# Two heads in one 32-row block of the context tile: contexts of eight heads in a row, half the context transposes and copies

**Trace summary.** How to read it: one execution, slowest core, us unless ns; L and a number is a source line. 1 busy time by engine, 2 the same in 40 slices (tenths; PEclk the granted TensorE clock), 3 DMA queues, 4 the chain that set the end, 5 groups by cost and what they waited for, 6 DMA issues and landing times.

```text
span 262.7 us, 5939 instructions
## 1 busy us (share of the span) xinstructions
PE 224.4 (85%) x1867; PEld 173.0 (66%) x1896; DVE 205.4 (78%) x912; ACT 188.0 (72%) x408; POOL 84.0 (32%) x112
## 2 busy tenths in 40 slices
PE   0507459969988999999999999999999999998991
PEld 0306247756766777777777777787777768866871
DVE  3783528767998699869887988799879897964896
ACT  2420508758878987988798889878987877687580
POOL 3627205022603440362027112801280250010572
PEclk9999957979999999999999999999999999999998
DMA  4993998799589969977997799679977960000005
GB/s 127 327 262 81 220 329 268 170 303 332 151 178 303 335 186 214 348 228 204 214 335 236 192 240 343 211 183 246 341 220 181 297 204 0 2 2 2 0 17 143
DMA packets 55602, 53.68 MB, mean 204 GB/s; under 512 B 4546, under 2 KB 53987, under 8 KB 54564
## 3 DMA queue, kind: packets, MB, share of 16 engines
q1 hardware_dynamic: 54956, 52.53, 71.4%
q10 hardware_dynamic: 616, 0.79, 1.2%
HBM read 45.97 MB, written 7.34 MB: 203 GB/s over the span
## 4 chain that ended last, share of the span: by engine, by line
PE 58%; issue 15%; DVE 8%; DMA 6%; POOL 6%; SPq 5%; ACT 1%; DVEq 0%; POOLq 0%; ACTq 0%
PE bank L910 20%; PE bank L981 10%; PE bank L953 9%; PE bank L1034 6%; PE bank L950 4%; PE bank L1049 4%; SPq L216 3%; POOL F L339 3%; DMA qstack<-qparts_dram 3%; DMA x_sb<-in_x 2%; DMA qparts_dram<-parts 2%; DVE F L736 1%; PE bank L1059 1%; DVE x_sb L872 1%; POOL rstd L349 1%
## 5 line engine op out<-in xcount | busy, mean ns | idle before, releaser
L736 DVE CUSTOM_DVE_ANT_0 F<-bank,F 128x256 f32<-128x256 f32 x256 | 96.8, 419 | 36.0 <-PE bank L953 35.8
L504 ACT ACTIVATE PT<-bank 128x512 f32<-128x512 f32 x128 | 73.1, 589 | 23.2 <-PE bank L910 22.3
L910 PE MATMUL bank<-idf,F 128*128 128x128 f32 x512 | 79.1, 278 | 0.7 <-ACT PT L504 0.7
L910 PEld LDWEIGHTS bank<-idf,F 128*128 128x128 f32 x512 | 61.5, 144 | 4.5 <-issue 2.4
L514 ACT ACTIVATE F<-F,mx 128x256 f32<-128x256 f32 x128 | 57.8, 502 | 8.0 <-DVE mx L736 7.4
L953 PE MATMUL bank<-kstack,qstack 72*128 72x256 bf16 x256 | 51.2, 282 | 3.4 <-DMA kstack<-kparts_dram 1.5
L748 DVE TENSOR_SCALAR F<-F,mx 128x256 f32<-128x256 f32 x128 | 42.1, 371 | 0.0
L339 POOL TENSOR_TENSOR F<-F,maskb 128x512 f32<-128x512 f32 x32 | 37.2, 1172 | 3.2 <-DMA F<-in_fside 3.1
L953 PEld LDWEIGHTS bank<-kstack,qstack 72*128 72x128 bf16 x256 | 25.9, 102 | 16.2 <-issue 2.1
L950 PE MATMUL bank<-maskb,idb 128*128 128x512 bf16 x67 | 27.2, 406 | 10.0 <-DMA qstack<-qparts_dram 9.6
L347 POOL TENSOR_SCALAR rstd<-mv 128x2 f32<-128x2 f32 (+2 forms) x16 | 3.6, 226 | 100.4 <-DVE mv L792 88.0
(11 more groups left out here) (127 smaller groups left out, 309.0 us busy)
## 6 DMA issues: line engine op xcount, KB each, us to landing
F<-in_fside SPq DMA_DIRECT2D x32, 1024.0 KB, 11.8
kparts_dram<-parts SPq DMA_DIRECT2D x24, 192.0 KB, 2.5
kstack<-kparts_dram SPq DMA_DIRECT2D x7, 576.0 KB
qstack<-qparts_dram SPq DMA_DIRECT2D x21, 192.0 KB
qparts_dram<-parts SPq DMA_DIRECT2D x7, 192.0 KB, 3.0
x_sb<-in_x SPq DMA_DIRECT2D x8, 128.0 KB, 6.6
out<-x_sb SPq DMA_DIRECT2D x3, 256.0 KB, 2.3
mask_sb<-in_mask SPq DMA_DIRECT2D x8, 64.0 KB, 9.5
```

The lines of the kernel that those rows point to most:

```text
L504: nc.scalar.activation(PT[:, k % NPT, :, :], ZB[k % 2][:, :].rearrange("p (t q) -> p t q", t=QT), ACT.Exp, scale=(-1.0 if center_engine(h) ...
L736: last = nc.vector.tensor_tensor_reduce(out=F[:, r, h % G, t, :], in0=SB[h % 2][:, t * S:(t + 1) * S], in1=F[:, r, h % G, t, :], scale=1.0 ...
L910: return mm(dst, src, idf[:, :], start=start, stop=stop, is_transpose=True)
```

**Old kernel.**

- time, median of 3 runs (lowest to highest): 267.44 us (262.36 to 269.38)
- the profiled execution: 264.47 us, span 262.7 us
- TensorE matmul (PE), busy: 224.4 us, 85% of the span
- TensorE weight load (PEld), busy: 173.0 us, 66%
- VectorE (DVE), busy: 205.4 us, 78%
- ScalarE (ACT), busy: 188.0 us, 72%
- GpSimd (POOL), busy: 84.0 us, 32%
- mean granted TensorE clock: 0.97 of full speed

**Task.**

```python
emb = silu(sin_emb(timestep)) @ W_ada + b_ada
scale, shift = split(emb[:, None, :], 2, axis=-1)
x = ln(src) * (1.0 + scale) + shift
q, k, v = heads(x @ Wq + bq), heads(x @ Wk + bk), heads(x @ Wv + bv)   # 16 heads of 8
scores = einsum('bhqd,bhkd->bhqk', q / sqrt(HEAD_DIM), k) + attention_bias
scores = where(src_mask, -inf, scores)
probs = softmax(scores, axis=-1)
ctx = einsum('bhqk,bhkd->bhqd', probs, v)
x = x + (ctx.reshape(B, S, D) @ Wo + bo)
h = ln(x) * g2 + beta2
x = x + gelu2(h @ W1 + b1) @ W2 + b2
# then: down-projection, gelu, expert, up-projection, residual, layer norm
```

**Change tried.** Two heads now share a 32-row block of the context tile: heads s and s+4 of a group of eight. The value tile keeps its 32 columns for each head, with the values in columns 16 to 23 and the one in column 24; the matmul of the first head of a pair takes 32 columns that begin at column 16 of its own block, that of the second takes its block from column 0, and both add into the same PSUM block. So one bank holds a whole item: one copy to `ctxA` for each item where there were two, four transposes where there were eight, and one bank of turned context where there were two. The context matmuls keep their number and size, but run for eight heads in a row, in slots 5 and 13 (the last item's last eight heads in two halves). The ring of exponentials grows from 8 heads to 12. The denominators are fixed with one VectorE instruction where there were two; the division stays at two, each over half the heads. The row maxima are stored in the new order of the heads.

```diff
-    NPT = 8
+    NPT = 12
-        vaug = sb("vaug", [P, 2, QT, H, 32])
+        vaug = sb("vaug", [P, 2 * QT * H + 1, 32])
-        ctxA = sb("ctxA", [P, NG, S])
+        ctxA = sb("ctxA", [P, NG // 2, S])
-        def turned_ctx_banks(c):
-            return SB if c == B - 1 else (MB, MC)
+        def turned_ctx_bank(c):
+            return SB[0] if c == B - 1 else MB
+        def place(h):
+            return h // (2 * G) * 2 * G + 2 * (h % G) + h % (2 * G) // G
...
         def using(n, h):
-            s = H * n + h - LAG - (G - 1) - 2
-            return (s // H, s % H // G) if 0 <= s < B * H and s % G == 0 else None
+            s = H * n + h - LAG - (2 * G - 1) - 2
+            return (s // H, s % H // (2 * G)) if 0 <= s < B * H and s % (2 * G) == 0 else None
...
-            def ctxA_out(c, j):
-                act.wait_ge(sm["ctx_done"], NG * c + 2 * (j + 1))
+            def ctxA_out(c):
+                act.wait_ge(sm["ctx_done"], NG * (c + 1))
                 if c >= 1:
                     act.wait_ge(sm["tc_done"], 2 * c)
-                nc.scalar.activation(ctxA[:, 2 * j:2 * j + 2, :],
-                                     CB[:, :].rearrange("p (g q) -> p g q", g=2), ACT.Copy
+                nc.scalar.activation(ctxA[:, :, :], CB[:, :].rearrange("p (g q) -> p g q", g=2), ACT.Copy
                                      ).then_inc(sm["ctxA_ready"], 1)
...
-                    if w is not None and w[1] % 2 == 1:
-                        ctxA_out(w[0], w[1] // 2)
+                    if w is not None and w[1] == 1:
+                        ctxA_out(w[0])
...
-                for t in range(QT):
-                    last = nc.vector.tensor_tensor(out=csum[:, t, :], in0=tb[t][:, :, HD],
-                                                   in1=nanfix[:, c % 2, t, :], op=ALU.add)
-                last.then_inc(sm["rsum_fixed"], 1)
+                tb = turned_ctx_bank(c)[:, :].rearrange("p (k e) -> p k e", e=2 * HD)
+                sums = csum[:, :, :].rearrange("p t h -> p (t h)")
+                nc.vector.tensor_tensor(out=sums, in0=tb[:, :, HD],
+                                        in1=nanfix[:, c % 2, :, :].rearrange("p t h -> p (t h)"), op=ALU.add
+                                        ).then_inc(sm["rsum_fixed"], 1)
...
-                for t in range(QT):
+                for r in range(2):
                     last = nc.vector.tensor_tensor(
-                        out=ctxn[:, t, :].rearrange("p (h d) -> p h d", h=H), in0=tb[t][:, :, 0:HD],
-                        in1=csum[:, t, :].unsqueeze(2).to_broadcast([P, H, HD]), op=ALU.mult)
+                        out=ctxn[:, :, :].rearrange("p t (g r j d) -> p (t g) r j d", g=2, r=2, j=G)[:, :, r, :, :],
+                        in0=tb.rearrange("p (k j r) e -> p k j r e", j=G, r=2)[:, :, :, r, 0:HD],
+                        in1=sums.rearrange("p (k j r) -> p k j r", j=G, r=2)[:, :, :, r].unsqueeze(3)
+                        .to_broadcast([P, 2 * QT, G, HD]), op=ALU.mult)
...
-            def context(c, g):
-                pe.wait_ge(sm["probs_ready"], H * c + G * (g + 1))
-                if g == 0:
+            def values(c, kt, h):
+                at = ((c % 2 * QT + kt) * H + h) * 32 + 2 * HD * (1 - h % (2 * G) // G)
+                return vaug[:, :, :].rearrange("p k e -> p (k e)")[:, at:at + 32]
+            def context_half(c, g, r):
+                first = G * (2 * g + r)
+                pe.wait_ge(sm["probs_ready"], H * c + first + G)
+                if first == 0:
                     pe.wait_ge(sm["v_ready"], c + 1)
-                if g % 2 == 0 and NG * c + g >= 2:
-                    pe.wait_ge(sm["ctxA_ready"], (NG * c + g) // 2)
+                    if c >= 1:
+                        pe.wait_ge(sm["ctxA_ready"], c)
                 for kt in range(QT):
                     for j in range(G):
-                        h = G * g + j
-                        last = mm(CB[32 * j:32 * j + 32, (g % 2) * S:(g % 2 + 1) * S],
-                                  vaug[:, c % 2, kt, h, :], PT[:, (H * c + h) % NPT, kt, :],
-                                  start=(kt == 0), stop=(kt == QT - 1))
+                        s = first + j
+                        last = mm(CB[32 * j:32 * j + 32, g * S:(g + 1) * S],
+                                  values(c, kt, s), PT[:, (H * c + s) % NPT, kt, :],
+                                  start=(r == 0 and kt == 0), stop=(r == 1 and kt == QT - 1))
                 last.then_inc(sm["ctx_done"], 1)
+            def context(c, g):
+                if (c, g) != (B - 1, 1):
+                    context_half(c, g, 0)
+                context_half(c, g, 1)
             def turn_ctx(c):
-                pe.wait_ge(sm["ctxA_ready"], 2 * (c + 1))
+                pe.wait_ge(sm["ctxA_ready"], c + 1)
...
-                    for g in range(NG):
-                        last = turn(turned_ctx_banks(c)[t][:, g * P:(g + 1) * P], ctxA[:, g, t * P:(t + 1) * P])
+                    for g in range(2):
+                        last = turn(turned_ctx_bank(c)[:, (2 * t + g) * P:(2 * t + g + 1) * P],
+                                    ctxA[:, g, t * P:(t + 1) * P])
...
             drain = {(0, 13): [(adapter_weights, 0), (adapter_weights, 1)],
+                     (B, 1): [(context_half, z, 1, 0)],
```

More of the change, by code:

```diff
@@ L306, in _ @@
             pool.memset(exponent[:, :], -0.5).then_inc(sm["exponent_set"], 1)
-            pool.memset(vaug[:, :, :, :, :], 0.0).then_inc(sm["ones_set"], 1)
+            pool.memset(vaug[:, :, :], 0.0).then_inc(sm["ones_set"], 1)
             pool.wait_ge(sm["ones_set"], 1)
-            pool.memset(vaug[:, :, :, :, HD:HD + 1], 1.0).then_inc(sm["ones_set"], 1)
+            pool.memset(vaug[:, 0:2 * QT * H, 3 * HD:3 * HD + 1], 1.0).then_inc(sm["ones_set"], 1)
             def nan_fix(n):
@@ L513, in center @@
                     z = F[:, r, h % G, t, :]
-                    last = nc.scalar.activation(z, z, ACT.Identity, bias=mx[:, n % 2, t, h:h + 1], scale=-1.0)
+                    last = nc.scalar.activation(z, z, ACT.Identity, bias=mx[:, n % 2, t, place(h):place(h) + 1],
+                                                scale=-1.0)
                 last.then_inc(sm["act_centered"], 1)
-            def ctxA_out(c, j):
-                act.wait_ge(sm["ctx_done"], NG * c + 2 * (j + 1))
+            def ctxA_out(c):
+                act.wait_ge(sm["ctx_done"], NG * (c + 1))
                 if c >= 1:
                     act.wait_ge(sm["tc_done"], 2 * c)
-                nc.scalar.activation(ctxA[:, 2 * j:2 * j + 2, :],
-                                     CB[:, :].rearrange("p (g q) -> p g q", g=2), ACT.Copy
+                nc.scalar.activation(ctxA[:, :, :], CB[:, :].rearrange("p (g q) -> p g q", g=2), ACT.Copy
                                      ).then_inc(sm["ctxA_ready"], 1)
@@ L738, in scores @@
                         scale=1.0, scalar=-3.4e38, op0=ALU.add, op1=ALU.max,
-                        accum_out=mx[:, n % 2, t, h:h + 1])
+                        accum_out=mx[:, n % 2, t, place(h):place(h) + 1])
                 last.then_inc(sm["scores_read"], 1)
@@ L747, in center @@
                     z = F[:, r, h % G, t, :]
-                    last = nc.vector.tensor_scalar(z, z, mx[:, n % 2, t, h:h + 1], None, ALU.subtract)
+                    last = nc.vector.tensor_scalar(z, z, mx[:, n % 2, t, place(h):place(h) + 1], None, ALU.subtract)
                 last.then_inc(sm["vec_centered"], 1)
@@ L758, in v_out @@
                     last = nc.vector.tensor_tensor(
-                        out=vaug[:, b % 2, t, :, 0:HD],
+                        out=vaug[:, (b % 2 * QT + t) * H:(b % 2 * QT + t + 1) * H, 2 * HD:3 * HD],
                         in0=MA[:, t * D:(t + 1) * D].rearrange("p (h d) -> p h d", h=H),
@@ L769, in norm_ctx @@
                     dve.wait_ge(sm["tc2_done"], c)
-                tb = [bank[:, :].rearrange("p (h e) -> p h e", h=H) for bank in turned_ctx_banks(c)]
-                for t in range(QT):
-                    last = nc.vector.tensor_tensor(out=csum[:, t, :], in0=tb[t][:, :, HD],
-                                                   in1=nanfix[:, c % 2, t, :], op=ALU.add)
-                last.then_inc(sm["rsum_fixed"], 1)
+                tb = turned_ctx_bank(c)[:, :].rearrange("p (k e) -> p k e", e=2 * HD)
[3 more added lines that the diff above has]
+                                        ).then_inc(sm["rsum_fixed"], 1)
                 dve.wait_ge(sm["rsum_fixed"], c + 1)
@@ L1101, in up_project @@
                 if b == z:
-                    pe.wait_ge(sm["ctxA_ready"], 2 * B)
+                    pe.wait_ge(sm["ctxA_ready"], B)
                 pe.wait_ge(sm["ghid_ready"], b + 1)
```

**Forecast.** TensorE was taken to set the pace, with VectorE holding slots 6 to 10; +3.6 us and some +1 us, less 1 to 1.5 us given back, summed to about +3 us, 270.3; expected 270.0 us, range 264.0 to 273.5.

**After the run.** Run time went up by 1.3%.

The changed kernel takes 267.15 us (median of 4 runs, 266.99 to 269.05) beside 265.93 us for the kernel before (median of 4 runs, 262.36 to 269.38). The ratio is 1.0128, with a 95% interval of 1.0069 to 1.0188: slower by about 1.3%, with less work on TensorE and ScalarE. Medians are over all executions, while ratios compare only the fast ones, since some executions of the same kernel are over 1.5% longer than its fastest.

The account below looks back on a forecast made before the run.

Parts of the forecast that it names:

- VectorE's unbroken work: Slot 6's scores to the divided context: VectorE works without a gap from 143.49 to 150.67 us, holding the stretch to 7.3 us.
- the hold: At the divided context's turning back: it waits for VectorE's chain, only 0.1 us shorter, leaving TensorE idle about 1.0 us.
- 1.44 us taken out: End of slot 6's scores to the turned-back context: of 1.44 us of TensorE work removed, only 0.4 us is gained.
- the moved run: Context matmuls moved from slot 9 to slot 13: they cost their full 1.00 us there.
- The net: Each item with all of VectorE's work in the stretch: +0.6 us, over six items +3.6 us.
- The move from slot 1 to slot 5: Context matmuls leaving slot 1 thin another stretch: may cost 0.1 to 0.3 us an item, some +1 us.
- 0.44 us of transposes: Four of eight context transposes removed: 0.44 us less TensorE work an item, 3.5 us over eight items.
- the first item and the tail: Transposes removed in the first item and the tail: they give back 1 to 1.5 us.
- The six items: Items with all of VectorE's work in the stretch: +3.6 us, and some +1 us for the move from slot 1.
- The rival: VectorE's 3.6 us idle an item absorbs its lag, TensorE stays full: 263.4 us; no separate chance given.

**Why the prediction was right, and which terms were mis-sized.**

**The main cause.** The change took TensorE work out of the one stretch of each item that VectorE was about to hold, slots 6 to 10, and put most of it where TensorE was full. An item went from 25.50 to 26.11 us, while TensorE's busy time in it fell from 25.27 to 24.91 us. With only the order of the context matmuls changed an item took 26.17 us; with only the tile changed 25.38 us. Moving the run of slot 9 to slot 13 alone gave 26.13 us, moving the run of slot 1 to slot 5 alone 25.31 us. So the loss of an item is the emptied slot 9.

**The mechanism.** The prediction said that VectorE's unbroken work from the scores of slot 6 on sets a floor under the stretch, so that removed TensorE work becomes idle time. That is shown from both sides: four transposes more in slot 8 (0.44 us) left an item at 26.07 us, and 0.40 us of VectorE work less, with TensorE's work unchanged, brought it to 25.75 us, 25.71 once steady.

**Where the floor acts.** The prediction put the hold at the division of the context, to be turned back in slot 10. The trace shows it earlier: the scores of slot 10 wait until VectorE has read those of slot 8, because scores alternate between two banks; the feed-forward matmuls (1.73 us) and the turning back only come behind them. The two holds nearly tie: VectorE ends the division at 150.09 us, TensorE the feed-forward at 150.10, and no run separates them.

**The sizes.** From the end of slot 6's scores to the turned-back context the stretch went from 7.88 us (143.45 to 151.33) to 7.62 us (142.96 to 150.58): 0.26 us gained of 1.44 us taken out, where 0.4 was forecast. (The prediction read the end of the stretch as about 151.1 us; its row, 0.44 us from 150.89, gives 151.33.) The rest of the item went from 17.62 to 18.49 us, +0.87, where 1.00 was forecast for the moved run. Eight heads in a row take 1.86 us against two runs of 1.00, so the matmuls in the rest grew by 3.72 - 3.00 = 0.72 us only; the other 0.15 us is not separated. The net, +0.61 us an item, is the +0.6 that was forecast, by two errors that nearly cancel.

**The term that failed.** The move from slot 1 to slot 5 was given 0.1 to 0.3 us in each item. In the full items it cost nothing when made alone (25.31 us against 25.38 with every run in its old slot); that stretch had room. It cost in the last two items instead.

**The saving.** The prediction counted 0.44 us of transposes as lost in the stretch, and had the first item and the tail give back 1 to 1.5 us. Even with the old order only 0.12 us an item was saved, since VectorE holds the scores of slot 9 there too. The first full item took 22.88 us between its projections against 23.91, but no saving is shown by it: in the kernel before TensorE waited 1.0 us in this stretch for a load of the queries, in the changed one it did not. With each transpose done twice it waited 1.9 us for the load, and the stretch took 24.51 us.

```profile
PE bank L950 <- DMA qstack<-qparts_dram: 1.0, 1, 1.0
```

The tail gained about 0.35 us: from the last item's context transposes (the rows below, before and after) to the end it took 22.6 us against 23.0.

```profile
239.74 1.04 PE L910 MATMUL bank<-idf,ctxA 128*128 128x128 f32 x8
...
242.58 0.60 PE L916 MATMUL bank<-idf,ctxA 128*128 128x128 f32 x4
```

**The last two items.** In the profiled execution of each kernel, from the last query projection to these transposes, the changed kernel took 55.30 us, the kernel before 52.10: 3.20 us more, where two items at the loss above make 1.22. With only the tile changed it was 51.85 us, with only the run of slot 9 moved 54.30, with only the run of slot 1 moved 56.40 (a spell at the lower clock in it), so here both moves cost. One reason is in the traces: around slot 1 of the last item with scores, one pair of VectorE's instructions takes 1.6 us in both kernels, and with no context run in that slot TensorE waits 1.07 us for VectorE, where it waited 0.36. The rest of the extra 2 us is not separated.

**The sum.** The forecast was 270.0 us from a median of 267.44, a ratio of 1.010; the measured one is 1.013. It came this near partly by luck. The six items that were forecast at +3.6 and some +1 us cost 2.43 us (the first four) + 3.20 us (the last two) = 5.63 us in the two profiled executions, and the transposes gave back 0.35 us where 1 to 1.5 was forecast. The spans differ by only 2.5 us because the changed kernel reached the first of these items 2.79 us earlier, 1.0 us of it for the load; whether any of that belongs to the change is not shown.

**The rival.** That VectorE's idle time of each item would take up the lag, for 263.4 us, failed for the order and held in part for the tile: with the tile alone the kernel took 261.8 us beside 263.8 us for the kernel before on the same chip, ratio 0.992.

**What to carry to other kernels.**

A full engine's work is worth its time only in those stretches where no other engine stands close behind: before moving or removing it, take the stretch between two hand-overs and set the other engine's unbroken work beside it. Work of a full engine that is spread over the schedule is also what keeps the other engines fed, so a schedule with a lower total can lose when it leaves empty a stretch that another engine paces. The loss need not be the same everywhere: the move that was free in the full items cost time in the last two, where VectorE was slower. Here the tile and the order were separable, and each had its own sign.

**What was not expected of the hardware.**

VectorE's fp32 `tensor_scalar` from SBUF to SBUF took up to 1.19 us, where 0.34 is its median, while GpSimd ran its masking. In the changed kernel's last item with scores, two of them took 1.61 us during two masking instructions of GpSimd: the first took 0.49 us and ended at 211.95, when GpSimd's first had ended at 211.87; the second took 1.19 us. The pair took 0.75 us an item earlier, beside a single masking instruction that ended at 185.76. VectorE's score reading, which takes one operand from PSUM, kept its 0.42 us at 211.11 us in the same stretch. The change did not bring this: the kernel before has such a pair of 1.62 us. The rows are from the timelines of all engines, after and, last, before.

```profile
210.67 2.31 POOL L343 TENSOR_TENSOR F<-F,maskb 128x512 f32<-128x512 f32 x2
...
211.11 0.42 DVE L740 CUSTOM_DVE_ANT_0 F<-bank,F 128x256 f32<-128x256 f32 x1
...
211.46 1.61 DVE L805 TENSOR_SCALAR z<-x,mv,rstd 128x128 f32<-128x128 f32 x2
...
211.87 1.19 DVE L805 TENSOR_SCALAR z<-x,mv,rstd 128x128 f32<-128x128 f32 x1
```

```profile
210.10 1.62 DVE L799 TENSOR_SCALAR z<-x,mv,rstd 128x128 f32<-128x128 f32 x2
```

The Trainium skill (SBUF — State Buffer, Who interferes with whom) states that VectorE and GpSimd share a pair of SBUF ports as an exclusive lock, that `tensor_scalar` can take it, and that the loser stands still for the whole of the winner's instruction. The trace agrees: VectorE's two ended at 211.95 and 213.07 us, just behind GpSimd's two at 211.87 and 212.98.

The same shows in VectorE's busy time of an item, which grew from 21.89 to 22.36 us with an instruction less: in the new order a centering pair runs beside GpSimd's masking and takes 1.29 us, 0.65 before. It lies ahead of VectorE's 1.99 us of idle time.

In the kernel with only the run of slot 1 moved to slot 5, a drop of the clock followed. Two pairs of VectorE's instructions took 1.62 and 1.60 us in the last item with scores, TensorE was busy for only 2.37 of 4.40 us, and the granted clock then fell to 0.54 for 3.6 us, about its lower level (1.2 GHz), though TensorE was busy for 3.55 of them. In windows of that trace the column behind the last engine is the clock:

```profile
208.00:212.40 4.40, 2.37 (x18) 1.45 (x15) 4.40 (x13) 3.05 (x7) 2.56 (x3) 0.99 0.77 251
212.40:216.00 3.60, 3.55 (x12) 2.59 (x13) 2.74 (x11) 1.65 (x4) 1.15 (x1) 0.54 0.02 5
```

This execution took 265.2 us, where the median of that kernel is 262.3; whether the others have the drop is not known, and no run separated it from the waits for VectorE.
